# Two adjacent swaps in hand-written engine orders: the encoder product moved to the head of TensorE's step, the drain of the transposes ahead of the scaled copy on ScalarE

## The chip, the cores and the metric

One core of a Trainium2 chip runs the whole program. Times are device microseconds (us) of one launch, first to last instruction and what little lies around it; single instructions are given in ns or us as the profile gives them. Five engines run side by side, each through its own list of instructions in order, and they meet only at semaphores: TensorE (PE in the profile, its weight loads PEld), VectorE (DVE), ScalarE (ACT), GpSimd (POOL), and SyncE (SP), which here only starts transfers.

## The reference

100,000 nodes of 128 features, 50,000 edges sorted by their target.

```
h  = relu(layernorm(x))
x1 = x + segment_sum(h[src] @ W[edge_type], dst) + bias        # relational layer
h  = relu(layernorm(x1))
h  = leaky(h @ enc_w + enc_b)                                  # leaky(v) = max(v, 0.1 v)
for l in 0, 1:
    agg = segment_sum(h[src], dst) / max(degree, 1)
    h   = leaky(agg @ lin_l_w[l] + lin_l_b[l] + h @ lin_r_w[l])
out = x1 + h
```

## The kernel before

The program runs in stages, one behind the other: a set-up, `relational_pass`, `node_pass`, `layer_pass(1)` and a last sweep. The change touches `node_pass` alone.

`node_pass` does everything of the second layernorm, the encoder and layer 0. It walks 294 items (`ITEMS`), each 512 rows as a tile of 128 partitions by 4 x 128 floats. They come in 98 groups of three: items of type 0 and 1 (n % 3) are blocks of nodes, items of type 2 (`is_edges`) are 512 edges, whose source rows are recomputed so that nothing has to be gathered from the encoder's output. One group of three is called a beat below.

What happens to item n, with the instruction's line and the tile's name in the profile:

- VectorE adds x and the aggregated term (`add`, L1299, base_node), takes row statistics (`stats`, L1304, four of them), and once a beat turns them into scales for all three items: `mean_var` (L1314 to L1324, var_node), ScalarE's square root `deviation` (L1233, std_node), `scales` (L1332, L1334, rstd_node, shift_node).
- ScalarE normalizes with a Relu, four instructions of 128 columns (`normalize`, L1244, h_node).
- TensorE transposes the four 128x128 parts into a PSUM bank (`turn`, L1158, ht_ps_node).
- ScalarE copies that bank to SBUF (`keep_turned`, L1254, ht_node).
- TensorE multiplies by enc_w (`product`, g_ps_node): two matmuls of 512 columns for nodes (L1179), a bias matmul and four 128-column products, which show as eight records, for edges (L1171, L1175).
- ScalarE takes a tenth of it (`tenth`, tmp_node, L1264 for nodes, L1261 for edges) and VectorE the maximum (`leaky`, L1349 g_t_node, L1343 g_rows_node).
- Nodes: TensorE multiplies by w_r (`base_product`, L1187 and L1191, z_ps_node), ScalarE drains it (`keep_base`, L1271, done_node), SyncE stores it. Edges: TensorE sums runs of equal targets (`sum_runs`, L1202, sum_ps_node, with VectorE's masks same_node and open_node), VectorE carries sums across tiles (`carry_on`, L1380, sums_node), TensorE multiplies by w_l (`to_rows`, L1211, row_ps_node), VectorE scales (`finish`, L1389), GpSimd scatters the rows.

No scheduler decides the order. Each engine has one loop over n in which the steps of different items are written one behind the other, item n's late steps beside item n+2's early ones, and the engine does them in just that order; a wait holds up all that is written behind it. The ring sizes that matter: h_node, ht_node, ht_ps_node, g_ps_node and tmp_node have two buffers each.

VectorE's loop, which the change leaves as it is, does per n: `carry_on(n-4)`, `add(n+4)`, `stats(n+4)`, `mean_var`, `scales(n+1)`, `leaky(n-2)`, then `select(n)`, `find_open(n-1)`, `finish(n-6)` where the type fits. In TensorE's loop `sum_runs` comes in steps with n % 3 = 2, `base_product` in the others, `to_rows` in steps with n % 3 = 1. In ScalarE's loop `deviation` comes in steps with n % 3 = 2, `keep_base` in steps with n % 3 = 1 and 2.

Of the kernel before, what the change touches and what calls it, by code (L numbers as in the profile page):

```python
# [68 lines left out]
def gnn_kernel(nc, x, src, dst, etype, basis_w, w_comp, h_bias, enc_w, enc_b, lin_l_w, lin_l_b,  # L69
# [20 lines left out]
    with ctx:  # L90
# [894 lines left out]
        def node_pass():  # L985

            X_TILES = 4
            ITEMS = 3 * (T // X_TILES)
# [7 lines left out]
            with ExitStack() as st:  # L996
# [51 lines left out]
                def is_edges(n):  # L1048
                    return n % 3 == 2

                def block_of(n):
                    return n // 3 * 2 + n % 3

                def valid(n, edges):
                    return 0 <= n < ITEMS and is_edges(n) == edges
# [9 lines left out]
                with nc.Block() as block:  # L1065
# [85 lines left out]
                    @block.tensor  # L1151
                    def _(pe):
                        def turn(n):
                            pe.wait_ge(s_h, n + 1)
                            if n >= 2:
                                pe.wait_ge(s_ht, n - 1)
                            for j in range(NB):
                                last = nc.tensor.transpose(ht_ps[n % 2][:, j * P:(j + 1) * P],  # L1158
                                                           h[:, n % 2, j * P:(j + 1) * P], ident[:])
                            last.then_inc(s_turn, 1)  # L1160

                        def wait_g_bank(n):

                            if n >= 0:
                                pe.wait_ge(s_leaky, n + 1)

                        def product(n):
                            pe.wait_ge(s_ht, n + 1)
                            wait_g_bank(n - 2)
                            if is_edges(n):  # L1170
                                nc.tensor.matmul(g_ps[n % 2][:], ones_bf[0:96, :],  # L1171
                                                 bias_parts[0:96, 0, :].unsqueeze(1).to_broadcast([96, NB, P]),
                                                 start=True, stop=False)
                                for j in range(NB):
                                    last = nc.tensor.matmul(g_ps[n % 2][:, j * P:(j + 1) * P],  # L1175
                                                            ht[:, n % 2, j * P:(j + 1) * P], w_enc[:],
                                                            start=False, stop=(j == NB - 1))
                            else:
                                last = nc.tensor.matmul(g_ps[n % 2][:], w_enc[:], ht[:, n % 2, :], start=True, stop=True)  # L1179
                            last.then_inc(s_g, 1)  # L1180

                        def base_product(n):
                            d = block_of(n)
                            pe.wait_ge(s_leaky, n + 1)
                            if d >= 2:
                                pe.wait_ge(s_kept, d - 1)
                            nc.tensor.matmul(z_ps[d % 2][:], ones_bf[0:96, :],  # L1187
                                             bias_parts[0:96, 1, :].unsqueeze(1).to_broadcast([96, NB, P]),
                                             start=True, stop=False)
                            for j in range(NB):  # L1190
                                last = nc.tensor.matmul(z_ps[d % 2][:, j * P:(j + 1) * P],  # L1191
                                                        g_t[:, d % 2, j * P:(j + 1) * P], w_r[:, 0, :],
                                                        start=False, stop=(j == NB - 1))
                            last.then_inc(s_z, 1)

                        def sum_runs(i):
                            pe.wait_ge(s_leaky, 3 * i + 3)
                            pe.wait_ge(s_same, i + 1)
                            if i:
                                pe.wait_ge(s_carried, i * X_TILES)  # L1200
                            for j in range(X_TILES):
                                last = nc.tensor.matmul(sum_ps[:, j * P:(j + 1) * P], g_rows[:, i % 2, j * P:(j + 1) * P],  # L1202
                                                        same[:, i % 2, j, :], start=True, stop=True)
                            last.then_inc(s_summed, 1)

                        def to_rows(i):
                            pe.wait_ge(s_carried, (i + 1) * X_TILES)
                            if i:
                                pe.wait_ge(s_rows, i)
                            for j in range(X_TILES):  # L1210
                                last = nc.tensor.matmul(row_ps[:, j * P:(j + 1) * P], sums[:, j, :], w_l[:, 0, :],  # L1211
                                                        start=True, stop=True)
                            last.then_inc(s_rowed, 1)

                        for n in range(ITEMS + 6):
                            if valid(n - 3, True):
                                sum_runs((n - 3) // 3)
                            if valid(n - 3, False):
                                base_product(n - 3)
                            if 1 <= n <= ITEMS:  # L1220
                                product(n - 1)
                            if valid(n - 5, True):
                                to_rows((n - 5) // 3)
                            if n < ITEMS:
                                turn(n)

                    @block.scalar
                    def _(act):
                        def deviation(b):
                            act.wait_ge(s_var, b + 1)  # L1230
                            if b >= 2:
                                act.wait_ge(s_rstd, b - 1)
                            nc.scalar.activation(std[:, b % 2, :], var[:, b % 2, :], ACT.Sqrt).then_inc(s_std, 1)  # L1233
# [16 lines left out]
                        def keep_turned(n):  # L1250
                            act.wait_ge(s_turn, n + 1)
                            if n >= 2:
                                act.wait_ge(s_g, n - 1)
                            nc.scalar.activation(ht[:, n % 2, :], ht_ps[n % 2][:], ACT.Copy).then_inc(s_ht, 1)  # L1254

                        def tenth(n):
                            act.wait_ge(s_g, n + 1)
                            if n >= 2:
                                act.wait_ge(s_leaky, n - 1)
                            if is_edges(n):  # L1260
                                nc.scalar.activation(tmp[:, n % 2, :], g_ps[n % 2][:], ACT.Copy,  # L1261
                                                     scale=SLOPE).then_inc(s_tenth, 1)
                            else:
                                nc.scalar.activation(tmp[:, n % 2, :], g_ps[n % 2][:], ACT.Identity, bias=tenth_col[:],  # L1264
                                                     scale=SLOPE).then_inc(s_tenth, 1)

                        def keep_base(d):
                            act.wait_ge(s_z, d + 1)
                            if d >= DONE:
                                act.wait_ge(s_stored[d % DONE], uses(d - DONE, DONE))  # L1270
                            nc.scalar.activation(done[:, d % DONE, :], z_ps[d % 2][:], ACT.Copy).then_inc(s_kept, 1)  # L1271

                        act.wait_ge(s_start, 2)
                        for n in range(-1, ITEMS + 4):
                            if (n + 1) % 3 == 0 and n + 1 < ITEMS:
                                deviation((n + 1) // 3)
                            if 0 <= n - 2 < ITEMS:
                                tenth(n - 2)
                            if 1 <= n <= ITEMS:
                                keep_turned(n - 1)  # L1280
                            if 0 <= n < ITEMS:
                                normalize(n, 0, 2)
                            if valid(n - 4, False):
                                keep_base(block_of(n - 4))
                            if 0 <= n < ITEMS:
                                normalize(n, 2, NB)
# [671 lines left out]
```

## Time and profile before

| | us |
|---|---|
| median of 3 runs | 3649.39 (3647.71 to 3654.89) |
| the profiled execution | 3647.71 |
| its span, first to last instruction | 3645.6 |
| relational pass and what is ahead of it | 0 to 1239 |
| node pass (first base_node to last scatter) | 1239 to 2302 |
| layer pass 1 and the last sweep | 2302 to 3645.6 |

The span is the time from the first instruction's start to the last one's end. Busy time is the time in which an engine had at least one instruction under way; instructions of one engine overlap a little, so that the distance between two starts is shorter than the first one's duration. Mean granted TensorE clock over the span: 0.893, where 1.00 is 2.4 GHz and 0.50 is 1.2 GHz.

### The profile page before, as it was taken

What the parts mean: (1) busy time and instruction counts of PE and PEld (TensorE: products, weight loads), DVE (VectorE), ACT (ScalarE), POOL (GpSimd) and SP (SyncE); (2) the same over time, 40 slices, a digit from 0 to 9 for tenths busy, and PEclk for the clock granted to TensorE, in tenths of its full rate; (3) what the DMA queues carried; (4) which work ended last, traced back from release to release, by engine and by line L of the source; (5) the groups of instructions that cost most, each with busy time, mean ns of one, the idle gap of its engine ahead of it and who ended that gap; (6) DMA issues with size and microseconds to landing.
All of it is one profiled execution on the core that took longest, in us unless ns stands there. A gap on an engine that the chain in (4) does not pass through costs nothing. (4 is left out here: it accounts for less than half of the span.)

```text
span 3645.6 us, 58608 instructions
## 1 busy us (share of the span) xinstructions
PE 2416.4 (66%) x13938; PEld 1765.4 (48%) x13938; DVE 3003.8 (82%) x8321; ACT 1899.4 (52%) x4979; POOL 2486.9 (68%) x2363
## 2 busy tenths in 40 slices
PE   0669999999999588888888888478777780000000
PEld 0435555555555366666666666377777770000000
DVE  2569999999999699999999999688898884555665
ACT  0346666666666588888888888255454550000000
POOL 0257777777777577777777777666666645676665
PEclk9989999999999899999999999799999995555555
DMA  8776667666664599999999997599999988999998
GB/s 252 295 267 194 201 208 209 208 210 211 210 202 129 194 280 281 289 287 291 290 292 290 292 295 233 201 376 380 387 389 387 379 333 347 416 416 416 415 413 329
DMA packets 664350, 1065.77 MB, mean 292 GB/s; under 512 B 74065, under 2 KB 379651, under 8 KB 657586
## 3 DMA queue, kind: packets, MB, share of 16 engines
q1 hardware_dynamic: 486572, 599.67, 50.3%
q10 hardware_dynamic: 95904, 305.70, 21.0%
q0 software_dynamic: 81536, 156.64, 13.2%
q8 instruction: 121, 1.98, 0.2%
q14 instruction: 217, 1.78, 0.1%
HBM read 596.92 MB, written 488.74 MB: 298 GB/s over the span
## 5 line engine op out<-in xcount | busy, mean ns | idle before, releaser
L946 PE MATMUL y_ps_rel<-w_basis,ht_rel 128*128 128x512 f32 x1568 | 754.1, 604 | 56.0 <-DVE two_rel L815 55.7
L1694 POOL DMA_INDIRECT gat_l<-base_and_means,src_c x392 | 459.0, 1171 | 211.5 <-DVE act_gat_l L1801 107.4
L1699 POOL DMA_INDIRECT means<-late_l,put_c x392 | 418.0, 1066 | 232.1 <-issue 114.4
L1084 POOL DMA_INDIRECT base_and_means<-rows_node,odd_c x392 | 423.7, 1081 | 146.3 <-issue 122.7
L668 POOL DMA_INDIRECT gat_rel<-in_x_dram,src_c x392 | 401.3, 1024 | 157.3 <-issue 81.7
L1244 ACT ACTIVATE h_node<-base_node,shift_node,rstd_node 128x128 f32<-128x128 f32 x1176 | 500.4, 483 | 1.6 <-DVE shift_node L1334 1.6
L677 POOL DMA_INDIRECT agg<-rows_rel,put_c x392 | 401.8, 1025 | 134.2 <-issue 99.9
L1075 POOL DMA_INDIRECT term_node<-agg,src_c x392 | 380.8, 971 | 128.0 <-issue 118.9
L815 DVE SCALAR_TENSOR_TENSOR two_rel<-y_ps_rel,coef,two_rel 128x128 f32<-128x128 f32 x1568 | 438.0, 341 | 0.0
L946 PEld LDWEIGHTS y_ps_rel<-w_basis,ht_rel 128*128 128x128 f32 x1568 | 265.7, 192 | 266.9 <-issue 171.2
L1624 DVE TENSOR_TENSOR last_z_l<-last_z_l,node_done_l 128x1024 f32<-128x1024 f32 x98 | 120.2, 1227 | 268.3 <-DMA node_done_l<-means 268.3
L957 PEld LDWEIGHTS sum_ps_rel<-same_rel,two_rel 128*128 128x128 f32 x1568 | 237.3, 192 | 189.0 <-issue 120.2
L885 ACT ACTIVATE part_rel<-y_ps_rel,coef 128x128 f32<-128x128 f32 x784 | 242.3, 360 | 138.4 <-PE y_ps_rel L946 117.2
L1899 PE MATMUL sum_ps_l<-same_l,act_gat_l 128*128 128x128 f32 x784 | 167.7, 297 | 153.0 <-DVE act_gat_l L1804 118.4
L1304 DVE BATCH_NORM_STATS2 st_node<-base_node 128x6 f32<-128x128 f32 x1176 | 256.5, 281 | 10.2
L1158 PE MATMUL ht_ps_node<-ident,h_node 128*128 128x128 f32 x1176 | 188.5, 283 | 104.8 <-ACT h_node L1244 104.7
L1541 ACT ACTIVATE ht_l<-ht_ps_l 128x512 f32<-128x512 f32 x196 | 116.9, 597 | 264.6 <-PE ht_ps_l L1533 225.7
L815 DVE SCALAR_TENSOR_TENSOR two_rel<-y_ps_rel,coef,part_rel 128x128 f32<-128x128 f32 x784 | 236.2, 342 | 11.9 <-ACT part_rel L885 11.6
L957 PE MATMUL sum_ps_rel<-same_rel,two_rel 128*128 128x128 f32 x1568 | 238.4, 275 | 0.6 <-DVE sums_rel L827 0.6
L1158 PEld LDWEIGHTS ht_ps_node<-ident,h_node 128*128 128x128 f32 x1176 | 128.7, 141 | 206.4 <-ACT h_node L1244 206.1
L1551 PEld LDWEIGHTS z_ps_l<-w_r,ht_l 128*128 128x128 f32 x1568 | 215.0, 199 | 8.6
L1551 PE MATMUL z_ps_l<-w_r,ht_l 128*128 128x128 f32 x1568 | 213.9, 281 | 0.0
(167 smaller groups left out, 5993.2 us busy)
## 6 DMA issues: line engine op xcount, KB each, us to landing
pairs_l<-base_and_means SPq DMA_DIRECT2D x196, 512.0 KB, 7.7
base_and_means<-zero_row SPq DMA_DIRECT2D x49, 1024.0 KB
means<-zero_row SPq DMA_DIRECT2D x49, 1024.0 KB
first_node<-in_x_dram SPq DMA_DIRECT2D x196, 256.0 KB
term_node<-agg SPq DMA_DIRECT2D x196, 256.0 KB
x<-base_node SPq DMA_DIRECT2D x196, 256.0 KB
base_and_means<-done_node SPq DMA_DIRECT2D x196, 256.0 KB
z<-node_done_l ACTq DMA_DIRECT2D x196, 256.0 KB, 7.3
```

Source lines behind the costliest of these rows:

```text
L668: nc.gpsimd.indirect_dma_start(gat[:, g, j, :], None, x, bass.IndirectOffsetOnAxis(ap=src_c[:, t:t + 1], axis=0)).then_inc(s_gathered[g][j ...
L677: nc.gpsimd.indirect_dma_start(agg, bass.IndirectOffsetOnAxis(ap=put_c[:, t:t + 1], axis=0), rows[:, q, j, :], None, bounds_check=N - 1, o ...
L815: nc.vector.scalar_tensor_tensor(acc[:, a, :], y[:, b * P:(b + 1) * P], c, prior, ALU.mult, ALU.add).then_inc(s_acc, 1)
L946: nc.tensor.matmul(y_ps[(q + j) % 2][:, c * 512:(c + 1) * 512], ht[:, q, j, :], w_basis[:, 4 * c:4 * c + 4, :], start=True, stop=True).the ...
L957: last = nc.tensor.matmul(sum_ps[s][:, 0:P], two[:, j, a, :], same[:, q, j, :], start=(a == 0), stop=(a == 1))
L1075: nc.gpsimd.indirect_dma_start(term[:, q, j * P:(j + 1) * P], None, agg, bass.IndirectOffsetOnAxis(ap=src_c[:, t:t + 1], axis=0)).then_inc ...
L1084: nc.gpsimd.indirect_dma_start(pair.rearrange("n (k f) -> (n k) f", k=2), bass.IndirectOffsetOnAxis(ap=odd_c[:, t:t + 1], axis=0), rows[:, ...
L1158: last = nc.tensor.transpose(ht_ps[n % 2][:, j * P:(j + 1) * P], h[:, n % 2, j * P:(j + 1) * P], ident[:])
L1244: last = nc.scalar.activation(h[:, n % 2, j * P:(j + 1) * P], base[:, n % SLOTS, j * P:(j + 1) * P], ACT.Relu, bias=shift[:, b % 2, c:c + ...
L1551: last = nc.tensor.matmul(z_ps[c % 2][:, j * P:(j + 1) * P], ht[:, c % 2, j * P:(j + 1) * P], w_r[:, w.layer, :], start=False, stop=(j == ...
L1694: nc.gpsimd.indirect_dma_start(gat[:, q, j, :], None, source, bass.IndirectOffsetOnAxis(ap=src_c[:, t:t + 1], axis=0)).then_inc(s_gathered ...
L1699: nc.gpsimd.indirect_dma_start(means1, bass.IndirectOffsetOnAxis(ap=put_c[:, t:t + 1], axis=0), rows_, None, bounds_check=N - 1, oob_is_er ...
```

## The change

Two pairs of calls trade places. On TensorE, `product(n-1)` moves from behind `sum_runs` and `base_product` to the head of the step. On ScalarE, `keep_turned(n-1)` moves from behind `tenth(n-2)` to ahead of it. Every call keeps its item, its operands and its waits; no instruction is added or removed.

```diff
@@ TensorE's loop
                         for n in range(ITEMS + 6):
+                            if 1 <= n <= ITEMS:
+                                product(n - 1)
                             if valid(n - 3, True):
                                 sum_runs((n - 3) // 3)
                             if valid(n - 3, False):
                                 base_product(n - 3)
-                            if 1 <= n <= ITEMS:
-                                product(n - 1)
                             if valid(n - 5, True):
                                 to_rows((n - 5) // 3)
                             if n < ITEMS:
@@ ScalarE's loop
                         for n in range(-1, ITEMS + 4):
                             if (n + 1) % 3 == 0 and n + 1 < ITEMS:
                                 deviation((n + 1) // 3)
+                            if 1 <= n <= ITEMS:
+                                keep_turned(n - 1)
                             if 0 <= n - 2 < ITEMS:
                                 tenth(n - 2)
-                            if 1 <= n <= ITEMS:
-                                keep_turned(n - 1)
                             if 0 <= n < ITEMS:
                                 normalize(n, 0, 2)
                             if valid(n - 4, False):
```

`turn(n)` stays the last call of TensorE's step, and the second half of `normalize(n)` the last of ScalarE's.

## Rows read from the trace of the kernel before

**Rows 1.** The page, busy tenths in 40 slices of 91 us, VectorE's line:
```profile
DVE  2569999999999699999999999688898884555665
```
**Rows 2.** By stretch: length; busy PE, PEld, DVE, ACT, POOL; clock, DMA share, GB/s:
```profile
1700.00:1800.00 100.00, 83.95 (x557) 65.59 (x557) 97.03 (x300) 87.19 (x198) 77.15 (x76) 1.00 0.94 291
...
2500.00:2550.00 50.00, 40.04 (x307) 36.94 (x305) 44.34 (x77) 25.36 (x60) 33.51 (x30) 0.97 1.01 381
```
**Rows 3.** Waits from 1300 to 2200 us, all engines:
```profile
PEld z_ps_node L1187 <- DVE g_t_node L1349: 100.8, 84, 1.5
ACT std_node L1233 <- DVE var_node L1324: 92.2, 85, 1.4
PE ht_ps_node L1158 <- ACT h_node L1244: 63.7, 84, 0.9
```
**Rows 4.** VectorE: two carries one beat apart in the timeline, and all of that line:
```profile
1700.78 1.49 DVE L1380 SCALAR_TENSOR_TENSOR sums_node<-open_node,sums_node,sum_ps_node 128x128 f32<-128x128 f32 x4
...
1711.44 1.49 DVE L1380 SCALAR_TENSOR_TENSOR sums_node<-open_node,sums_node,sum_ps_node 128x128 f32<-128x128 f32 x4
...
L1380 DVE SCALAR_TENSOR_TENSOR sums_node<-open_node,sums_node,sum_ps_node x392: 335/348/349, 1263.4 to 2292.8; 128x128 f32<-128x128 f32 x196
```
**Rows 5.** Timeline of ScalarE (start, length, line, tiles, count, idle before):
```profile
1711.35 0.60 ACT L1254 ACTIVATE ht_node<-ht_ps_node 128x512 f32<-128x512 f32 x1 [0.17 <-PE ht_ps_node L1158]
1711.84 1.64 ACT L1244 ACTIVATE h_node<-base_node,shift_node,rstd_node 128x128 f32<-128x128 f32 x4
...
1718.02 0.67 ACT L1264 ACTIVATE tmp_node<-g_ps_node,tenth_col 128x512 f32<-128x512 f32 x1
1718.65 0.60 ACT L1254 ACTIVATE ht_node<-ht_ps_node 128x512 f32<-128x512 f32 x1
1719.14 0.87 ACT L1244 ACTIVATE h_node<-base_node,shift_node,rstd_node 128x128 f32<-128x128 f32 x2
1719.91 0.58 ACT L1271 ACTIVATE done_node<-z_ps_node 128x512 f32<-128x512 f32 x1
1720.39 0.87 ACT L1244 ACTIVATE h_node<-base_node,shift_node,rstd_node 128x128 f32<-128x128 f32 x2
```
**Rows 6.** Timeline of TensorE, the same beat:
```profile
1710.66 0.66 PE L1158 MATMUL ht_ps_node<-ident,h_node 128*128 128x128 f32 x4 [0.77 <-ACT h_node L1244]
1711.15 0.38 PE L1187 MATMUL z_ps_node<-bias_parts,ones_bf 96*128 96x512 bf16 x1
...
1712.26 0.38 PE L1171 MATMUL g_ps_node<-bias_parts,ones_bf 96*128 96x512 bf16 x1
...
1716.26 1.02 PE L1179 MATMUL g_ps_node<-ht_node,w_enc 128*128 128x512 f32 x2
1717.12 1.05 PE L1211 MATMUL row_ps_node<-w_l,sums_node 128*128 128x128 f32 x8
1718.01 0.60 PE L1158 MATMUL ht_ps_node<-ident,h_node 128*128 128x128 f32 x4
1718.53 1.16 PE L1202 MATMUL sum_ps_node<-same_node,g_rows_node 128*128 128x128 f32 x8
1719.52 1.02 PE L1179 MATMUL g_ps_node<-ht_node,w_enc 128*128 128x512 f32 x2
```
**Rows 7.** Timeline of the pass's first items, where a product waits for its ht:
```profile
1250.09 2.07 PE L1179 MATMUL g_ps_node<-ht_node,w_enc 128*128 128x512 f32 x2 [0.69 <-ACT ht_node L1254]
...
1253.06 0.60 ACT L1254 ACTIVATE ht_node<-ht_ps_node 128x512 f32<-128x512 f32 x1 [0.17 <-PE ht_ps_node L1158]
...
1253.70 0.30 PEld L1179 LDWEIGHTS g_ps_node<-ht_node,w_enc 128*128 128x128 f32 x2 [1.09 <-ACT ht_node L1254]
1253.71 1.12 PE L1179 MATMUL g_ps_node<-ht_node,w_enc 128*128 128x512 f32 x2 [0.69 <-ACT ht_node L1254]
```
**Rows 8.** VectorE's longest waits in the pass's end, 2278 to 2296 us:
```profile
DVE g_rows_node L1343 <- ACT tmp_node L1261: 3.1, 2, 1.6
DVE g_t_node L1349 <- ACT tmp_node L1264: 2.6, 1, 2.6
```

## The prediction

> **What bounds the kernel now.** I read the page first. Its slices put the node pass at slices 14 to 25, and VectorE's line shows nines through all of it [rows 1]. Then the busy time by stretch: in a middle stretch of the pass VectorE is busy 97.0%, ScalarE 87.2%, TensorE 84.0%, the DMA engines 94%, at a granted clock of 1.00 [rows 2]. A share says little by itself, so next the waits. Through 900 us, 85 beats, three pairs carry nearly all of the waiting between the computing engines: TensorE's base_product waits 100.8 us (its weight loads) for VectorE's leaky, ScalarE's square root waits 92.2 us for VectorE's var, and TensorE's turn waits 63.7 us for ScalarE's h [rows 3]. No wait of VectorE is among them. Its line of carries comes 10.66 us after the same line of the beat before [rows 4]. So the beat is VectorE's own work, back to back, and the other two engines have some slack in each beat: ScalarE about 92.2/85 = 1.08 us ahead of the square root and 0.17 us ahead of one ht [rows 3, 5], TensorE 0.77 us in one turn and some 1 us in one base_product [rows 3, 6]. A reordering of ScalarE and TensorE can therefore not shorten the steady beat; it can only leave it at 10.66 us or, if it costs more than the slack, lengthen it.
>
> **The change, part by part.** No instruction comes or goes, so the whole question is what each engine now waits for.
>
> Before, three calls lay one behind the other with cover between. ScalarE ends h(n-1), TensorE turns it, and meanwhile ScalarE does tenth(n-2), 0.63 us from its start to that of ht [rows 5]; the turn takes 0.60 to 0.66 us [rows 6]; so ht starts after almost no wait (0.17 us in one of three steps [rows 5]). In the same way, while ScalarE copies ht (0.60 us), TensorE does sum_runs or base_product, and finds ht ready.
>
> After, the two covers are gone at once. ScalarE's last call of a step is the second half of h(n-1), and its next one (but for the 0.21 us square root, once a beat) is the copy of the bank which that very h must first pass through TensorE to fill. TensorE's last call of a step is that turn, and its next one is the product that needs the copy. What is queued behind the waiting copy on ScalarE: tenth, for which VectorE's leaky waits, and all of the next h. What is queued behind the waiting product on TensorE: base_product or sum_runs, to_rows and the next turn. So in each step both engines meet twice, and the step becomes a closed loop: copy ht, then the slower of (TensorE: product and what else is in the step) and (ScalarE: tenth, h, keep_base), then turn, then the next copy.
>
> I add that loop up, each step from the start of its ht to the start of the next. Distances between starts are used for calls that follow one another, durations where the other engine waits for the end.
>
> - The copy takes 0.60 us and the product starts 0.05 us behind its end (1253.06 + 0.60 to 1253.71) [rows 7]: 0.65. From h to a turn I take the same 0.05. From the end of a turn to ht it is 0.03 (1710.66 + 0.66 to 1711.35) [rows 5, 6].
> - TensorE: base_product 1.11 (1711.15 to 1712.26), and I take the same for the edges' product, which has the same form; the nodes' product 0.86 (1716.26 to 1717.12); to_rows 0.89; sum_runs 0.99; a turn 0.60 where TensorE comes to it straight from other work and 0.66 where it waited [rows 6].
> - A product behind a wait has its first weight load in the open: 1.12 us against 1.02 [rows 6, 7], so 0.96 for the nodes' one.
> - ScalarE: ht to the next call 0.49; tenth 0.63 to its successor (the edges' is of the same size and not on the path); four h in a row 1.64 to the end; otherwise two h 0.77, keep_base 0.48, two h 0.87 to the end [rows 5].
>
> Steps with n % 3 = 0 (product of the edges, base_product, turn): TensorE comes to the turn at 0.65 + 1.11 + 1.11 = 2.87, ScalarE's h is there at 0.49 + 0.63 + 1.64 + 0.05 = 2.81. Step: 2.87 + 0.60 + 0.03 = 3.50 us.
>
> Steps with n % 3 = 1 (product, base_product, to_rows, turn): TensorE 0.65 + 0.96 + 1.11 + 0.89 = 3.61, ScalarE 0.49 + 0.63 + 0.77 + 0.48 + 0.87 + 0.05 = 3.29. Step: 3.61 + 0.63 = 4.24 us.
>
> Steps with n % 3 = 2 (product, sum_runs, turn): TensorE 0.65 + 0.96 + 0.99 = 2.60, ScalarE again 3.29. Step: 3.29 + 0.66 + 0.03 = 3.98 us. The square root lies in the time in which ScalarE waits for the turn, and costs nothing there while var is early; if var came late its 0.21 us would show.
>
> Sum: 3.50 + 4.24 + 3.98 = 11.72 us against the 10.66 us that VectorE needs. The loop is the longer one, so it becomes the beat: +1.06 us. VectorE then has 1.06 us of idle in a beat and stays in order behind it; what it feeds to TensorE (leaky) is asked for a step later than it is made. From the first carry to the last there are 392/4 - 1 = 97 beats [rows 4]: 97 x 1.06 = 103 us. Transfers cost nothing: they are started as before and their share falls from 0.94 to about 0.94 x 10.66/11.72 = 0.86 [rows 2]. Fill and end of the pass hold the same calls at the same distance in items; I count them as nothing, give or take 5 us. The relational pass and layer pass 1 are other loops and don't move.
>
> The sum is made on the profiled execution, 3647.7 us: 3647.7 + 103 = 3751. Against the median of the runs, 3649.4, that is 2.8% more.
>
> **Bounds of the two unknowns.** That TensorE waits for a copy in every step is not in the steady beats of before. Downward: were TensorE's calls never the slower branch, ScalarE's would set each step, 2.81 + 0.63, 3.29 + 0.63 and 3.98: 11.34 us, +66 us, 3714. Upward: were no call of TensorE on the path to overlap its successor, each would count by its duration, 0.16 more for to_rows (1.05 against 0.89 [rows 6]) and I take as much for the two base_products, the two products, and 0.06 more for the two turns: +0.92 a beat, +89 us, 3840. I stay at 3751, since the same neighbours do overlap in the rows of before.
>
> TensorE's weight load might run ahead of the wait. The row says no: behind the wait for ht the load starts at 1253.70, 0.01 us ahead of its matmul and 0.04 us after the copy's end [rows 7]. The Trainium skill (TensorE: Matmul & The Clock Gate, Architectural detail) says that TensorE's queue can pull weight loads ahead of matmuls in flight. By that rule the 0.10 us in the open would go from the step with n % 3 = 1, and the sum would be 97 x 0.96 = 93 us, 3741; by the row it is 103. I go by the row.
>
> **Rivals.**
>
> *The clock falls.* TensorE's busy share drops to about 84 x 10.66/11.72 = 76%, with a gap in every step. In layer pass 1, at 80%, the granted clock is 0.97: 6% of the time at 1.2 GHz [rows 2]. A product took 2.07 us at the pass's start, where the clock was low, against 1.12 [rows 7]. If the node pass came to the same share, its TensorE pieces on the path (2.22 + 0.60, 2.96 + 0.60, 0.66: 7.04 us) would nearly double for 6% of the time: +0.42 us a beat, another 41 us, 3792. Against it: each gap is only 0.03 + 0.60 + 0.05 = 0.68 us, and today's of 0.77 us leave the clock at 1.00 [rows 2, 6]. The Trainium skill (TensorE: Matmul & The Clock Gate, What's actually happening) has it that the low clock is the default and activity lifts it; the trace agrees so far, with a low clock at this pass's start.
>
> *ScalarE alone sets the beat*, 3714, as worked out above: slower too, by 66 us.
>
> *The stalls fit into the slack: no change.* ScalarE has 12.8% idle, 1.37 us a beat [rows 2]. Three stalls of 0.03 + 0.63 + 0.05 = 0.71 us are 2.1 us; it would need stalls below 0.45 us each, that is a turn of 0.37 us, and the shortest shown is 0.60 [rows 6]. 3648.
>
> *Faster, by a shorter end.* In the pass's last beats, where VectorE has nothing left to add, it waits for tmp: 3.1 + 2.6 = 5.7 us [rows 8]. tmp hangs on the product, which now stands ahead of base_product and sum_runs. If the steady beat stayed VectorE's and each of these waits went, the pass would end 5.7 us sooner, 3642; over 0.2% it takes 7.3 us, so the fill must give 1.6 us as well. It decides only if the loop above stays under 10.66 us.
>
> **How the numbers follow.** Chances: the loop of both engines 0.72, ScalarE alone 0.09, the clock 0.09, no change 0.06, faster 0.04. The first three are slower by more than 0.2% (7.3 us, about what a measurement can tell here): 0.90. The likeliest gives 3751; the range takes in ScalarE alone and the clock, 3712 to 3795, and leaves out no change, faster and the far upper bound.
>
> **What would show it.** Right: carries about 11.7 us apart; VectorE's share in a middle stretch at 97.0 x 10.66/11.72 = 88%, with about 1.06 us of idle a beat ahead of leaky, put down to ScalarE's tmp; ScalarE waiting some 0.74 to 1.0 us for ht_ps in all steps (before: one of three) and no more for var; TensorE waiting 0.6 to 0.7 us for ht ahead of each product, and for h only in steps with n % 3 = 2; clock 1.00. Wrong: no wait ahead of the products, or VectorE still without idle time; a clock below 1.00 in the pass; or a var or leaky that comes late and so puts VectorE into the loop, which would show as waits for VectorE and a beat above 12 us.

## The result, and the profile after

| | us |
|---|---|
| before, median | 3648.55 (3647.1 to 3654.89, 4 runs) |
| after, median | 3754.73 (3751.85 to 3757.4, 4 runs) |
| ratio | 1.0287 (95% interval 1.027 to 1.0305) |
| profiled execution after | 3751.84, span 3749.7 |

The change costs 2.9%. The forecast was 3751, in a range of 3712 to 3795.

The page after, VectorE's line of tenths: eights have taken the place of the nines through the node pass (answers to [rows 1]).

```profile
DVE  3479999999998788888888888688888884555565
```

By stretch, with the columns of [rows 2], the same middle stretch: all four computing engines are less busy than before, VectorE by 8.3 points, TensorE by 5.9, ScalarE by 9.2, while the clock is still 1.00. No engine is full any more, which is what a loop through two engines looks like.

```profile
1700.00:1800.00 100.00, 78.08 (x505) 60.24 (x505) 88.73 (x276) 77.95 (x182) 67.69 (x68) 1.00 0.89 265
```

The waits from 1300 to 2200 us (what waited, on whom, us in total, times, longest) are a new set. In [rows 3] the square root and base_product waited for VectorE; both lines are gone. Now ScalarE's copy waits for the turn in every step (231 times in 77 beats), and both forms of the product wait for the copy in every step (154 + 77 times), 0.69 us each. VectorE, which waited for nothing, now waits once a beat for tmp. The loads of the weights wait for the copy too, in all 154 products of nodes, so none of them runs ahead of the wait.

```profile
ACT ht_node L1254 <- PE ht_ps_node L1158: 202.1, 231, 1.1
PEld g_ps_node L1179 <- ACT ht_node L1254: 142.2, 154, 0.9
PE g_ps_node L1179 <- ACT ht_node L1254: 105.7, 154, 0.7
...
DVE g_t_node L1349 <- ACT tmp_node L1264: 73.5, 77, 1.0
...
PE g_ps_node L1171 <- ACT ht_node L1254: 53.0, 77, 0.7
PE ht_ps_node L1158 <- ACT h_node L1244: 43.8, 77, 0.6
```

The loop itself can be walked in the timelines of ScalarE and TensorE, one beat (start, length, line, tiles, idle before; answers to [rows 5, 6]):

```profile
1703.54 0.60 ACT L1254 ACTIVATE ht_node<-ht_ps_node 128x512 f32<-128x512 f32 x1 [1.06 <-PE ht_ps_node L1158]
1704.03 0.68 ACT L1264 ACTIVATE tmp_node<-g_ps_node,tenth_col 128x512 f32<-128x512 f32 x1
1704.60 0.87 ACT L1244 ACTIVATE h_node<-base_node,shift_node,rstd_node 128x128 f32<-128x128 f32 x2
...
1707.47 0.60 ACT L1254 ACTIVATE ht_node<-ht_ps_node 128x512 f32<-128x512 f32 x1 [0.75 <-PE ht_ps_node L1158]
...
1710.98 0.60 ACT L1254 ACTIVATE ht_node<-ht_ps_node 128x512 f32<-128x512 f32 x1 [0.81 <-PE ht_ps_node L1158]
...
1715.24 0.60 ACT L1254 ACTIVATE ht_node<-ht_ps_node 128x512 f32<-128x512 f32 x1 [1.06 <-PE ht_ps_node L1158]
```

```profile
1704.19 1.13 PE L1179 MATMUL g_ps_node<-ht_node,w_enc 128*128 128x512 f32 x2 [0.69 <-ACT ht_node L1254]
1705.15 1.05 PE L1202 MATMUL sum_ps_node<-same_node,g_rows_node 128*128 128x128 f32 x8
1706.77 0.66 PE L1158 MATMUL ht_ps_node<-ident,h_node 128*128 128x128 f32 x4 [0.57 <-ACT h_node L1244]
1708.12 0.39 PE L1171 MATMUL g_ps_node<-bias_parts,ones_bf 96*128 96x512 bf16 x1 [0.69 <-ACT ht_node L1254]
...
1710.35 0.60 PE L1158 MATMUL ht_ps_node<-ident,h_node 128*128 128x128 f32 x4
1711.63 1.13 PE L1179 MATMUL g_ps_node<-ht_node,w_enc 128*128 128x512 f32 x2 [0.69 <-ACT ht_node L1254]
...
1714.60 0.60 PE L1158 MATMUL ht_ps_node<-ident,h_node 128*128 128x128 f32 x4
```

Read it in turns. The turn at 1706.77 ends at 1707.43; the copy starts at 1707.47 and ends at 1708.07; the product starts at 1708.12. While one of the two works, the other stands still. The turns at 1710.35 and 1714.60 have no wait before them: in those two steps TensorE comes to the turn later than h does. From copy to copy the three steps take 3.93 us (n % 3 = 2), 3.51 (n % 3 = 0) and 4.26 (n % 3 = 1), together 11.70; the forecast had 3.98, 3.50 and 4.24.

The carries, first to last (answers to [rows 4]): (2393.2 - 1261.6)/97 = 11.67 us a beat, against (2292.8 - 1263.4)/97 = 10.61 before. That is 102.2 us, out of 104.1 between the two spans. These means take in the pass's last beats, which are shorter; in the middle of the pass the carries come 11.70 us apart, and 10.66 to 10.67 before.

```profile
L1380 DVE SCALAR_TENSOR_TENSOR sums_node<-open_node,sums_node,sum_ps_node x392: 335/348/349, 1261.6 to 2393.2; 128x128 f32<-128x128 f32 x196
```

### The profile page after: what moved, and what is told of

Read it like the earlier page. It is cut to its first block and busy times, and to the rows that moved or that the text cites. A ratio compares the mean times of both kernels' runs of the same rounds, so it can differ in the third digit from the quotient of the medians.

```text
span 3749.7 us, 58608 instructions
## 1 busy us (share of the span) xinstructions
PE 2432.4 (65%) x13938; PEld 1774.0 (47%) x13938; DVE 3011.4 (80%) x8321; ACT 1879.4 (50%) x4979; POOL 2473.7 (66%) x2363
## 5 line engine op out<-in xcount | busy, mean ns | idle before, releaser
L1084 POOL DMA_INDIRECT base_and_means<-rows_node,odd_c x392 | 398.0, 1015 | 269.0 <-DVE rows_node L1389 162.9
L677 POOL DMA_INDIRECT agg<-rows_rel,put_c x392 | 400.3, 1021 | 134.6 <-issue 104.2
L1075 POOL DMA_INDIRECT term_node<-agg,src_c x392 | 391.5, 999 | 128.3 <-issue 119.6
L1179 PE MATMUL g_ps_node<-ht_node,w_enc 128*128 128x512 f32 x392 | 222.6, 650 | 134.5 <-ACT ht_node L1254 134.5
L1254 ACT ACTIVATE ht_node<-ht_ps_node 128x512 f32<-128x512 f32 x294 | 175.5, 597 | 259.9 <-PE ht_ps_node L1158 259.9
L1349 DVE SCALAR_TENSOR_TENSOR g_t_node<-g_ps_node,enc_col,tmp_node 128x512 f32<-128x512 f32 x196 | 145.6, 743 | 101.2 <-ACT tmp_node L1264 101.2
```

The costliest lines, as they stand in the source:

```text
L677: nc.gpsimd.indirect_dma_start(agg, bass.IndirectOffsetOnAxis(ap=put_c[:, t:t + 1], axis=0), rows[:, q, j, :], None, bounds_check=N - 1, o ...
L1075: nc.gpsimd.indirect_dma_start(term[:, q, j * P:(j + 1) * P], None, agg, bass.IndirectOffsetOnAxis(ap=src_c[:, t:t + 1], axis=0)).then_inc ...
L1084: nc.gpsimd.indirect_dma_start(pair.rearrange("n (k f) -> (n k) f", k=2), bass.IndirectOffsetOnAxis(ap=odd_c[:, t:t + 1], axis=0), rows[:, ...
```

## The experiments

Ratios are to the kernel before, run on the same chip, with a 95% interval. Beats are first to last carry by 97, as above, so they lie a little under the sum of the three steps, which are read in the middle of the pass.

**1 and 2: each swap alone.** In the first, only TensorE's loop is changed as in the diff; in the second, only ScalarE's.

```diff
 # experiment 1, TensorE's loop; ScalarE's as before
+                            if 1 <= n <= ITEMS:
+                                product(n - 1)
                             if valid(n - 3, True):
                                 sum_runs((n - 3) // 3)
...
 # experiment 2, ScalarE's loop; TensorE's as before
+                            if 1 <= n <= ITEMS:
+                                keep_turned(n - 1)
                             if 0 <= n - 2 < ITEMS:
                                 tenth(n - 2)
```

> Only TensorE's swap (product at the head of its step), ScalarE in the order of before. Two-engine loop: the copy still has tenth as its cover, so ScalarE's branch loses 0.57 us a step (2.18, 2.66, 2.66 us to the turn), but TensorE still waits 0.65 us for each copy: steps 3.50 + 4.24 + 3.35 = 11.09 us, +0.43 us a beat over 10.66, 97 beats, +42 us: about 3690, ratio 1.0115. Rival, ScalarE's wait alone makes the loss: no change, ratio 1.000. Rival, all of the loss lies in TensorE's wait: ratio 1.029.

> Only ScalarE's swap (copy ahead of tenth), TensorE in the order of before, so base_product or sum_runs covers the copy. Two-engine loop: ScalarE's branch sets each step, from turn to turn 3.44 + 3.82 + 3.92 = 11.18 us, +0.52 us a beat, 97 beats, +50 us: about 3699, ratio 1.014; TensorE waits for h in all three steps and for no copy. Rival, the loss is TensorE's wait for the copy: no change, ratio 1.000.

| | steps expected | steps measured | beat | ratio |
|---|---|---|---|---|
| 1, TensorE's swap | 3.50 + 4.24 + 3.35 | 3.52 + 4.26 + 3.35 | 11.09 | 1.0129 (1.0112 to 1.0146) |
| 2, ScalarE's swap | 3.44 + 3.82 + 3.92 | 3.45 + 3.84 + 3.93 | 11.18 | 1.0148 (1.0131 to 1.0165) |

The rivals that stood against them fall: neither wait alone makes the loss, and neither swap is free. The waits tell the two apart. Experiment 1, 1300 to 2200 us: TensorE waits for the copy, and VectorE waits not for tmp but for sum_ps: tenth stands ahead of the copy as before, and sum_runs still stands behind the product.

```profile
ACT ht_node L1254 <- PE ht_ps_node L1158: 165.5, 242, 1.0
PEld g_ps_node L1179 <- ACT ht_node L1254: 149.6, 162, 0.9
...
PE g_ps_node L1179 <- ACT ht_node L1254: 111.2, 162, 0.7
...
DVE sums_node L1380 <- PE sum_ps_node L1202: 29.7, 79, 0.4
```

Experiment 2, the same view: no product waits for a copy, and every turn (241 in 80 beats) waits for h, so ScalarE is the slower branch in every step.

```profile
PE ht_ps_node L1158 <- ACT h_node L1244: 188.7, 241, 1.5
ACT ht_node L1254 <- PE ht_ps_node L1158: 170.9, 240, 0.7
...
DVE g_t_node L1349 <- ACT tmp_node L1264: 37.6, 79, 0.5
```

The losses of the two, 0.48 and 0.57 us a beat by the carries, give 1.05 together, and both swaps at once lose 1.06. That they add up is no law: each is what is left above VectorE's beat.

**3: the changed kernel with to_rows behind the turn.** It keeps both swaps and asks whether TensorE's branch really sets the step with n % 3 = 1.

```diff
-                            if valid(n - 5, True):
-                                to_rows((n - 5) // 3)
                             if n < ITEMS:
                                 turn(n)
+                            if valid(n - 5, True):
+                                to_rows((n - 5) // 3)
```

> The changed kernel with to_rows behind turn in TensorE's step. Two-engine loop: in steps with n % 3 = 1 TensorE's branch to the turn falls from 3.61 to 2.72 us, ScalarE's (3.13) takes over, the step falls to 3.82; to_rows (0.89 us) then lies in TensorE's wait for the copy. Beat 3.50 + 3.82 + 3.92 = 11.24 us against 11.67 measured: -0.43 us, 97 beats, -42 us against the changed kernel: about 3712, ratio to before 1.0175. Rival, ScalarE's branch alone sets the beat: as the changed kernel, ratio 1.029.

Measured 1.0172 (1.0155 to 1.0189), 3713.55 us, 41 us less than the changed kernel's 3754.73; steps 3.52 + 3.83 + 3.94, beat 11.25. Its timeline of TensorE shows to_rows in the place where the wait for the copy was, and the product behind it waiting for nothing:

```profile
1708.00 0.66 PE L1158 MATMUL ht_ps_node<-ident,h_node 128*128 128x128 f32 x4 [0.26 <-ACT h_node L1244]
1708.49 1.06 PE L1211 MATMUL row_ps_node<-w_l,sums_node 128*128 128x128 f32 x8
1709.39 1.08 PE L1179 MATMUL g_ps_node<-ht_node,w_enc 128*128 128x512 f32 x2
```

So the rival "ScalarE alone sets the beat" is out: a call of TensorE's moved off the path shortened it. One call put as cover into one of three steps gives back two fifths of the loss.

**4 and 5: less VectorE work, before and after.** This asks who sets the beat in each kernel. The same edit is made in both: from the third edge item on, find_open writes one column of each tile and leaves out the other 127.

```diff
+                            w = P if i < 2 else 1
-                            nc.vector.tensor_tensor(open_[:, i % 2, :, :], columns(i),
-                                                    last_before.to_broadcast([P, X_TILES, P]),
+                            nc.vector.tensor_tensor(open_[:, i % 2, :, 0:w], columns(i)[:, :, 0:w],
+                                                    last_before.to_broadcast([P, X_TILES, w]),
```

> The kernel before with most of VectorE's find_open left out (from the third edge item on it writes one column of each tile, not 128, so the carries use wrong masks): about 0.5 us less VectorE work in a beat. If VectorE's own work is the beat before the change: 10.66 - 0.5 = 10.16 us, -49 us, ratio 0.987. Rival, the loop of TensorE and ScalarE already sets the beat before the change: ratio 1.000.

> The changed kernel with the same part of find_open left out. If the loop of TensorE and ScalarE is the beat after the change: nothing gained, beat 11.67, ratio to before 1.029. Rival, VectorE is still in the loop (its 10.66 us plus a wait for tmp of 1 us that it can't lose): -49 us against the changed kernel, ratio 1.015.

Experiment 5 came as expected: 1.0312 (1.0286 to 1.0337), beat 11.67, to the hundredth that of the changed kernel. The VectorE time set free went into its wait for tmp, 114.0 us in 77 beats against 73.5:

```profile
DVE g_t_node L1349 <- ACT tmp_node L1264: 114.0, 77, 1.5
```

VectorE is out of the loop after the change. Experiment 4 missed: 0.9956 (0.994 to 0.9972) where 0.987 was expected; beat 10.40, where 10.16 was. VectorE was the bound before, since less work for it made the kernel faster, but something stands a quarter of a microsecond behind it. The waits between 1300 and 2200 us hold one of VectorE ahead of `add` that was not there before. The profile names no releaser for it ("issue"). GpSimd has next to nothing but its own issue gaps: 104.2 + 100.6 us of them, 3.3 us put down to VectorE, and 692.1 us busy make up the whole 900 us.

```profile
POOL base_and_means L1084 <- issue: 104.2, 342, 0.3
POOL term_node L1075 <- issue: 100.6, 330, 0.3
...
DVE base_node L1299 <- issue: 23.8, 32, 1.9
```

GpSimd starts eight indirect transfers a beat. Its timeline of this kernel shows them 1.25 to 1.6 us apart, 0.30 us of each gap not counted as busy:

```profile
1703.39 1.02 POOL L1084 DMA_INDIRECT base_and_means<-rows_node,odd_c  x1 [0.31 <-issue]
1704.72 0.99 POOL L1084 DMA_INDIRECT base_and_means<-rows_node,odd_c  x1 [0.30 <-issue]
1706.01 0.98 POOL L1084 DMA_INDIRECT base_and_means<-rows_node,odd_c  x1 [0.30 <-issue]
1707.30 1.31 POOL L1075 DMA_INDIRECT term_node<-agg,src_c  x1 [0.30 <-issue]
```

683 of them in the 900 us are one in 1.318 us, and 8 x 1.318 = 10.54 us. That, or the transfers, with a share of 0.97 in the same stretch, could be what stands behind VectorE.

The beat of 10.40 is a mean of two stretches. These are the carries 2, 22, 24 and 92 of the timeline (the first of the pass is 0):

```profile
1278.52 1.49 DVE L1381 SCALAR_TENSOR_TENSOR sums_node<-open_node,sums_node,sum_ps_node 128x128 f32<-128x128 f32 x4
...
1481.37 1.49 DVE L1381 SCALAR_TENSOR_TENSOR sums_node<-open_node,sums_node,sum_ps_node 128x128 f32<-128x128 f32 x4
...
1501.63 1.49 DVE L1381 SCALAR_TENSOR_TENSOR sums_node<-open_node,sums_node,sum_ps_node 128x128 f32<-128x128 f32 x4
...
2219.73 1.49 DVE L1381 SCALAR_TENSOR_TENSOR sums_node<-open_node,sums_node,sum_ps_node 128x128 f32<-128x128 f32 x4
```

First (1481.37 - 1278.52)/20 = 10.14 us a beat, as was expected of VectorE; then (2219.73 - 1501.63)/68 = 10.56, GpSimd's pace. In between, the lead of the gathers over `add` is used up. From the end of the last gather for item 20 to the `add` of that item it is 1292.29 - 1278.29 - 0.94 = 13.1 us, for item 83 only 1505.80 - 1499.72 - 0.95 = 5.1 us (timelines of GpSimd and VectorE):

```profile
1278.29 0.94 POOL L1075 DMA_INDIRECT term_node<-agg,src_c  x1 [0.30 <-issue]
...
1292.29 0.68 DVE L1299 TENSOR_TENSOR base_node<-first_node,term_node 128x512 f32<-128x512 f32 x1
...
1499.72 0.95 POOL L1075 DMA_INDIRECT term_node<-agg,src_c  x1 [0.30 <-issue]
...
1505.80 0.69 DVE L1299 TENSOR_TENSOR base_node<-first_node,term_node 128x512 f32<-128x512 f32 x1 [0.44 <-issue]
```

Item 83 is where VectorE waits for the first time, and all 32 waits are of items with n % 3 = 2. Only those are gathered by GpSimd; their other load, from x_by_edge, is started some 40 us ahead. So what VectorE waits for is the gathered tile.

**6 and 7: what stands behind VectorE.** Both take the kernel of experiment 4. The sixth also leaves out every fourth scatter; the seventh also leaves out three quarters of the bytes of x that are loaded for the node items.

```diff
 # experiment 6 (and the two counts that wait for the scatters)
                             pool.wait_ge(s_rows, i + 1)
-                            for j in range(X_TILES):
+                            for j in range(X_TILES - 1):
...
 # experiment 7
-                                sp.dma_start(first[:, q, :], rows_of(x, at)).then_inc(s_load[q], DMA)
+                                w = BLOCK if n < SLOTS else P
+                                sp.dma_start(first[:, q, 0:w], rows_of(x, at)[:, 0:w]).then_inc(s_load[q], DMA)
```

> The kernel of the fourth experiment with one in four of GpSimd's scatters left out as well (the rows of every fourth tile of 128 edges are not written). Theory: with VectorE lightened, GpSimd's eight issues a beat (1.32 us apart, 10.5 us) set the beat. With seven it is 9.2 us, VectorE's 10.16 binds again: ratio 0.987 to 0.988 against the fourth experiment's 0.9956. Rival, the loads set it: about as the fourth, 0.995.

> The kernel of the fourth experiment with the loads of x for the node items cut to a quarter of their bytes from item 12 on (the rest of the tile keeps old values): 0.38 of some 3.1 MB a beat less, GpSimd's eight issues as they were. Theory, GpSimd's issue sets the beat of 10.5 us: no gain over the fourth, ratio 0.9956. Rival, the loads set it (VectorE waits for some of them there, DMA share 0.96): VectorE's 10.16 us binds again, ratio 0.988.

Experiment 6: 0.9851 (0.9834 to 0.9867), beat (2240.0 - 1259.8)/97 = 10.11 us, VectorE's work. By stretch, with the columns of [rows 2]: VectorE is back at 96.9% (871.67 of 900), at a DMA share of 0.98, so a share as high as that does not hold it up. It has no wait ahead of `add` any more.

```profile
1300.00:2200.00 900.00, 782.38 (x5238) 620.00 (x5239) 871.67 (x2841) 826.93 (x1865) 610.14 (x620) 1.00 0.98 298
```

Experiment 7: 0.9917 (0.9898 to 0.9935), beat 10.29, between the two expectations. Same view:

```profile
1300.00:2200.00 900.00, 770.87 (x5138) 607.23 (x5137) 858.00 (x2785) 809.32 (x1830) 689.77 (x691) 1.00 0.88 260
```

Experiment 6 takes away 64 KB a beat and gains 0.29 us a beat over experiment 4; experiment 7 takes away six times as much and gains 0.11. So it is GpSimd's issue that stands behind VectorE. Experiment 7 has the same two stretches as experiment 4: (1487.81 - 1285.01)/20 = 10.14 us a beat first, then (2215.41 - 1509.04)/68 = 10.39, with VectorE's 27 waits ahead of `add` again at items with n % 3 = 2 alone.

```profile
1285.01 1.49 DVE L1382 SCALAR_TENSOR_TENSOR sums_node<-open_node,sums_node,sum_ps_node 128x128 f32<-128x128 f32 x4
...
1487.81 1.49 DVE L1382 SCALAR_TENSOR_TENSOR sums_node<-open_node,sums_node,sum_ps_node 128x128 f32<-128x128 f32 x4
...
1509.04 1.49 DVE L1382 SCALAR_TENSOR_TENSOR sums_node<-open_node,sums_node,sum_ps_node 128x128 f32<-128x128 f32 x4
...
2215.41 1.49 DVE L1382 SCALAR_TENSOR_TENSOR sums_node<-open_node,sums_node,sum_ps_node 128x128 f32<-128x128 f32 x4
```

GpSimd's issues came 1.302 us apart there (691 in 900 us) instead of 1.318, and 8 x 1.302 = 10.42. The fewer bytes gave their gain by way of GpSimd, and not by loads that land earlier. Why its calls are shorter with fewer bytes under way isn't shown.

No version came out that is faster than the kernel before and computes all of it: the ones below 1.00 leave work out.

## Why the prediction was right, point by point

- *VectorE sets the beat before, 10.66 us.* Right; experiment 4 made the kernel faster by lightening it. What the prediction did not see is that GpSimd had almost nothing to spare either, with a busy share of 77% [rows 2]: in the kernel before its issue gaps fill the rest of the 900 us (690.8 busy, 106.9 + 102.1 in the two lines below, which [rows 3] leave out). The 672 gaps take 209.0 us, against 204.8 for as many in experiment 4, where it is full; that leaves some 4 us to spare in 84 beats. It does not enter the sum, since a slower beat only gives it room.

```profile
POOL base_and_means L1084 <- issue: 106.9, 337, 1.7
POOL term_node L1075 <- issue: 102.1, 335, 0.3
```

- *The two covers go, and a loop through both engines closes.* Right: all three steps of the beat show both waits. VectorE's share came to 88.7% (88% forecast), its idle time ahead of leaky to 73.5/77 = 0.95 us a beat (1.06 forecast). Experiments 1 and 2 take it apart into its halves.
- *The step lengths.* 3.50, 4.24 and 3.98 forecast, 3.51, 4.26 and 3.93 measured. The one that is off by more than 0.02 us has a mis-sized term: tenth to its successor, taken as 0.63. It was read from tenth to the copy [rows 5], and that copy was waiting for its turn (1718.01 + 0.60 + 0.03 = 1718.64 [rows 6]). After the change tenth is followed by h, at 1704.03 and 1704.60: 0.57. In the other two steps ScalarE's branch isn't the slower one, so the 0.06 us did not show. Nor did it show that the edges' tenth is not of the same size, as the prediction had it, but takes 0.47 to its successor (1711.48 to 1711.95 in the timeline after).
- *The slower branch: TensorE in two steps, ScalarE in one.* Right: in the 231 steps from 1300 to 2200 us the turn waits for h 77 times, once a beat, and experiment 3 moved TensorE's branch and gained 0.42 us a beat.
- *A product behind a wait costs 0.10 us more.* Right: 1704.19 to 1705.15 is 0.96, and its length is 1.13.
- *The square root is hidden.* Right: no wait for var is left, and it lies in the wait for the turn.
- *97 beats of +1.06 us, 103 us.* Measured 102.2 from the first carry to the last, and it is in part luck that the two are so close. In the middle of the pass a beat lost 11.70 - 10.67 = 1.03 us, 97 x 0.03 = 2.9 us less than forecast over the pass; the end, counted as nothing, gave 2.8 us of that back (below). Around the pass, the execution after is 1.8 us shorter ahead of the first carry and 3.7 us longer behind the last.
- *ScalarE alone, 11.34 us.* That bound mixes two turns. Where ScalarE sets the step the turn has waited and takes 0.66, so by the prediction's own terms each step has 0.69 behind the branch: 3.50 + 3.98 + 3.98 = 11.46 us, 3725 and not 3714. Both lie inside the range.
- *The clock stays.* Right: 1.00 from 1300 to 2200 us, with TensorE at 78% (76% forecast) and a gap of 0.69 us in every step. The clock rival is out by that row.
- *Transfers.* The share fell to 0.88 or 0.89 (0.86 forecast), hidden as said.
- *The end of the pass.* Counted as nothing, give or take 5 us; it cost 2.8. Before, two of the last three beats got shorter, 9.16 and 9.37 us by the carries instead of 10.67, as VectorE has nothing left to add there. After, the loop does not depend on VectorE's adds, and the beat before the last still takes 11.70. VectorE's waits for tmp in the last 18 us did not shrink: 5.7 us before [rows 8], 4.2 + 2.1 = 6.3 after, from 2378.4 to 2396.4 us.

```profile
DVE g_t_node L1349 <- ACT tmp_node L1264: 4.2, 2, 3.7
DVE rows_node L1389 <- PE row_ps_node L1211: 3.0, 2, 1.8
DVE g_rows_node L1343 <- ACT tmp_node L1261: 2.1, 1, 2.1
```

## What to carry to other kernels

In an order written by hand, a call that produces for another engine and the call that consumes that engine's answer want independent work between them, on both engines; take it away on both sides and the two run in turns, while each one's busy share falls. The cost of a reordering can be had before it is built: add up the closed loop from one copy to the next, with start-to-start distances within an engine and end-to-start ones across, and hold it against the beat of the engine that is full now. A mean beat can hide two stretches: an engine that is a little slower than the rest first uses up its lead, and only then does anyone wait for it. When reading a distance between starts, look whether the second instruction was itself waiting, above all where the profile shows no idle time because the first one's tail covers it.

## What was not expected of the hardware

GpSimd's indirect transfers of 128 rows of 512 bytes cost its queue about 1.3 us each, 1.0 us busy and 0.30 us that is counted as neither busy nor waiting for anyone. With eight in a beat of 10.5 us its share reads 77%, and it has no room at all. The number of starts (683 in 900 us, experiment 4) tells it, the share doesn't.
